# VectorE's 32x32 transposes in place of TensorE's for the attention output, with V copies and maxima moved to ScalarE

**Trace summary.** How to read it: one execution, slowest core, us unless ns; L and a number is a source line. 1 busy time by engine, 2 the same in 40 slices (tenths; PEclk the granted TensorE clock), 3 DMA queues, 4 the chain that set the end, 5 groups by cost and what they waited for, 6 DMA issues and landing times.

```text
span 2336.8 us, 54349 instructions
## 1 busy us (share of the span) xinstructions
PE 2051.3 (88%) x20646; PEld 1549.3 (66%) x20646; DVE 1574.7 (67%) x4516; ACT 1304.9 (56%) x2364; POOL 1114.2 (48%) x1300
## 2 busy tenths in 40 slices
PE   5888898898888898998998886998999999989982
PEld 3565665665666666666666664687878778877872
DVE  3566666666666666666666656267878788877885
ACT  2445445455444545455545543398777767767772
POOL 1024344444344444444444444306666666666676
PEclk8999999999999999999999997999999999999996
DMA  7234534534534534534444434579999999989995
GB/s 270 78 111 149 167 127 149 176 128 144 178 128 139 174 123 143 174 123 149 164 139 159 143 114 154 202 278 326 332 340 330 338 323 343 332 296 344 328 331 176
DMA packets 242065, 486.46 MB, mean 208 GB/s; under 512 B 25873, under 2 KB 125202, under 8 KB 241810
## 3 DMA queue, kind: packets, MB, share of 16 engines
q1 hardware_dynamic: 192658, 348.71, 43.4%
q0 software_dynamic: 49152, 134.28, 17.3%
HBM read 214.98 MB, written 267.91 MB: 207 GB/s over the span
## 4 chain that ended last, share of the span: by engine, by line
PE 58%; DVE 12%; POOL 9%; ACT 8%; DMA 7%; issue 6%; DVEq 0%; POOLq 0%; SPq 0%; ACTq 0%
POOL gb L1023 9%; PE A L478 7%; PE A L400 7%; PE A L517 7%; PE A L604 6%; PE A L427 6%; DMA gb<-yl,idx 5%; PE A L581 5%; PE A L458 4%; PE A L495 4%; PE A L562 3%; DVE ms L776 3%; PE A L536 2%; ACT ot L657 2%; DVE rr L945 2%
## 5 line engine op out<-in xcount | busy, mean ns | idle before, releaser
L1009 POOL DMA_INDIRECT xs<-xn,idx x512 | 500.9, 978 | 608.2 <-DVE idx L881 187.2
L1023 POOL DMA_INDIRECT gb<-yl,idx x512 | 496.2, 969 | 343.9 <-issue 174.5
L648 ACT ACTIVATE pr<-A 128x512 f32<-128x512 f32 x512 | 264.3, 603 | 386.6 <-PE A L482 386.6
L776 DVE TENSOR_REDUCE ms<-A 128x4 f32<-128x512 f32 x512 | 316.7, 680 | 68.6 <-PE A L458 67.5
L945 DVE SCALAR_TENSOR_TENSOR rr<-gb,gate,rr 128x256 f32<-128x256 f32 x512 | 248.6, 486 | 140.0 <-DMA gb<-yl,idx 121.3
L604 PE MATMUL A<-wt,hh 128*128 128x256 f32 x1144 | 240.7, 294 | 3.7 <-DVE hl L925 3.7
L478 PE MATMUL A<-qt,km 32*128 32x128 f32 x4096 | 220.3, 334 | 0.6 <-DVE mt L796 0.6
L517 PE MATMUL A<-wos,ot 128*128 128x256 f32 x512 | 153.5, 425 | 76.4 <-ACT ot L657 76.4
L478 PEld LDWEIGHTS A<-qt,km 32*128 32x128 f32 x4096 | 183.8, 210 | 49.4 <-issue 45.5
L562 PEld LDWEIGHTS A<-ident,xr 128*128 128x128 f32 x1400 | 161.1, 142 | 82.7 <-issue 68.1
L562 PE MATMUL A<-ident,xr 128*128 128x128 f32 x1400 | 185.1, 276 | 34.0 <-DVE xl L914 29.9
(11 more groups left out here) (137 smaller groups left out, 3914.1 us busy)
## 6 DMA issues: line engine op xcount, KB each, us to landing
xs<-empty SPq DMA_DIRECT2D x36, 2048.0 KB, 9.9
xr<-xs SPq DMA_DIRECT2D x143, 512.0 KB, 6.0
yl<-yo SPq DMA_DIRECT2D x143, 512.0 KB, 5.7
xb<-in_x SPq DMA_DIRECT2D x32, 512.0 KB, 11.3
cg<-in_ctx_t SPq DMA_DIRECT2D x32, 512.0 KB, 3.9
yd<-xb SPq DMA_DIRECT2D x32, 512.0 KB, 3.3
x2d<-xn SPq DMA_DIRECT2D x32, 512.0 KB, 3.1
xr<-x2d SPq DMA_DIRECT2D x32, 512.0 KB, 6.1
```

Of the source, the lines that this page charges most:

```text
L648: ac(pr[:, 4 * b:4 * b + 4, :].rearrange("p h s -> p (h s)"), banks[4 + b][:, :], ACT.Exp, scale=SCALE)\
L776: v.reduce_max(ms[n % 2][:, b, 0:4], banks[b][:, :].rearrange("p (h t) -> p h t", h=4), AX.X)\
L1009: q.indirect_dma_start(xs, bass.IndirectOffsetOnAxis(ap=idx[:, n, k:k + 1], axis=0), x2[g % 4][:, i, :], None).then_inc(sent[g % 4], 16)
L1023: q.indirect_dma_start(gb[n % NGB][:, k, :], None, yl[0:(last_page(g) + 1) * RT, :], bass.IndirectOffsetOnAxis(ap=idx[:, n, k:k + 1], axis ...
```

**Timings so far.**

- median of 3 runs: 2343.75 us (2338.73 to 2350.87)
- the profiled execution: 2339.02 us
- its span, first to last instruction: 2336.8 us
- mean granted TensorE clock: 0.959
- attention: first OP to last OP: 55 to about 1440 us

**Task.**

```python
x = x + xattn(layernorm(x), ctx, ctx, Wq, Wk, Wv, Wo)     # x, ctx: (128, 128, 256), 16 heads of 16
x = x + ffn(layernorm(x), ...)                            # 2 shared and 16 routed experts of 128, top 4

# in xattn
scores = einsum('bhse,bhte->bhst', qh, kh) / sqrt(16)
attn = softmax(scores, axis=-1)
out = einsum('bhst,bhtd->bshd', attn, vh).reshape(B, S, E)
return out @ Wo.T
```

**Change tried.** PV's matmuls write another layout, and TensorE's six transposes per sequence go away.

- PV: the heads of a 256-channel half c go to columns 256c to 256c + 255 of bank 5. Head 8c + 2q + e goes to partitions 32q to 32q + 31 and, of each 64 columns, to 32, those with parity e. So a matmul of 128 columns writes four runs of 32 with gaps of 32 between them.
- VectorE transposes the whole bank in 32x32 squares into `osb`; a square then holds 32 tokens by the 32 columns of a head. Reciprocal and multiplication read `osb` in SBUF, write `o`, and a second transpose in 32x32 squares brings `o` into `ot`. Each of the four waits for the one before. OP waits for the last (`ot_ready`).
- OTR and OT are gone on all engines. On VectorE, PV(n) stands where no step of its own was: behind S(n+1) and ahead of OP(n).
- ScalarE takes over the V copies (VA, VB) and the cast of the maxima (MT), and gives up the copies of PV and OT.
- MT moves from bank 5 to bank 7. The third and fourth scatter of a sequence are paced by the fills of MT(n+1) and OP(n).
- LN1 on VectorE gets a wait for its own statistics of the group before.

```diff
...
 
-ATT_BANKS = {"S": [0, 1, 2, 3], "K0": [4], "K1": [6], "Q0": [4], "Q1": [6], "VA": [4], "VB": [6], "PV": [5], "OTR": [7],
-             "MT": [5], "OT": [7], "XT": [1, 2], "XT2": [1, 2], "RL": [1], "RK": [1], "OP": [0], "ST": [4, 5, 6, 7]}
+ATT_BANKS = {"S": [0, 1, 2, 3], "K0": [4], "K1": [6], "Q0": [4], "Q1": [6], "VA": [4], "VB": [6], "PV": [5],
+             "MT": [7], "XT": [1, 2], "XT2": [1, 2], "RL": [1], "RK": [1], "OP": [0], "ST": [4, 5, 6, 7]}
 FFN_BANKS = {"TR": lambda u: [0, 1], "U": lambda r: [2 + r % 2], "DN": lambda u: [4 + 2 * (u % 2), 5 + 2 * (u % 2)]}
...
             out.append(("NA1", g + 2))
-        out += [second, ("OTR", n)]
+        out.append(second)
         if i == 0:
             out.append(("NA2", g - 1))
-        out += [("SC", s + 2), third, ("OT", n), ("SC", s + 3), ("MT", n + 1), ("OP", n), ("ST", n + 1)]
+        out += [("SC", s + 2), third, ("SC", s + 3), ("MT", n + 1), ("OP", n), ("ST", n + 1)]
         out += after
     g = G
     out += [("RK", g - 2), ("R2", g - 2), ("NA2", g - 1), ("XT2", g - 1), ("RL", g - 1), ("R1", g - 1), ("RK", g - 1), ("R2", g - 1)]
     out += [("SC", k) for k in range(TOPK * (B - 2 * GT - 1), TOPK * B)]
     last = {"SC": TOPK * B, "S": B, "MT": B, "ST": B, "VA": 2 * G, "VB": 2 * G}
-    return [(name, n) for name, n in out if 0 <= n < last.get(name, B if name in ("PV", "OTR", "OT", "OP") else G)]
+    return [(name, n) for name, n in out if 0 <= n < last.get(name, B if name in ("PV", "OP") else G)]
 
...
         mt = [sa(f"mt{k}", [P, P], BF16) for k in range(2)]
-        osb = sa("osb", [P, 4, P])
+        osb = sa("osb", [P, 4 * P])
         rd = sa("rd", [P, NH])
...
                 pe.wait_ge(m_lo, n + 1)
-                wait_free(pe, 5, "MT", n)
-                tr(banks[5][:, 0:P], ms[n % 2][:, :, :].rearrange("p b k -> p (b k)"), ident[:, :])\
-                    .then_inc(fill[5], 1)
+                wait_free(pe, 7, "MT", n)
+                tr(banks[7][:, 0:P], ms[n % 2][:, :, :].rearrange("p b k -> p (b k)"), ident[:, :])\
+                    .then_inc(fill[7], 1)
 
             def ST(n):
                 g, i = divmod(n, GT)
-                wait_drained(pe, 5, "MT", n)
+                wait_drained(pe, 7, "MT", n)
                 for b in range(4):
...
                 wait_free(pe, 5, "PV", n)
-                for b in range(4):
-                    wait_drained(pe, 4 + b, "ST", n)
-                    for q in range(4):
-                        h = 4 * b + q
-                        ins = mm(banks[5][32 * q:32 * q + 32, b * P:(b + 1) * P], vp[g % 2][:, i, h, :], pr[:, h, :],
-                                 start=True, stop=True)
+                for c in range(KC):
+                    wait_drained(pe, 4 + 2 * c, "ST", n)
+                    wait_drained(pe, 5 + 2 * c, "ST", n)
+                    for e in range(2):
+                        for q in range(4):
+                            h = 8 * c + 2 * q + e
+                            dst = banks[5][32 * q:32 * q + 32, 2 * c * P:2 * (c + 1) * P].rearrange("p (u e j) -> p e u j", u=4, e=2)
+                            ins = mm(dst[:, e, :, :], vp[g % 2][:, i, h, :], pr[:, h, :].rearrange("p (u j) -> p u j", u=4),
+                                     start=True, stop=True)
                 ins.then_inc(fill[5], 1)
 
-            def OTR(n):
-                wait_drained(pe, 5, "PV", n)
-                wait_free(pe, 7, "OTR", n)
-                for b in range(4):
-                    ins = tr(banks[7][:, b * P:(b + 1) * P], osb[:, b, :], ident[:, :])
-                ins.then_inc(fill[7], 1)
-
-            def OT(n):
-                wait_drained(pe, 7, "OTR", n)
-                flat = o[:, :, :].rearrange("p h d -> p (h d)")
-                for c in range(KC):
-                    ins = tr(banks[7][:, c * P:(c + 1) * P], flat[:, c * P:(c + 1) * P], ident[:, :])
-                ins.then_inc(fill[7], 1)
-
             def OP(n):
-                wait_drained(pe, 7, "OT", n)
+                pe.wait_ge(ot_ready, n + 1)
                 wait_free(pe, 0, "OP", n)
...
             run(ATT, {"K0": K0, "K1": K1, "Q0": Q0, "Q1": Q1, "VA": VA, "VB": VB, "XT": XT, "S": Sc, "MT": MT, "ST": ST,
-                      "PV": PV, "OTR": OTR, "OT": OT, "OP": OP, "XT2": XT2, "RL": RL, "RK": RK})
+                      "PV": PV, "OP": OP, "XT2": XT2, "RL": RL, "RK": RK})
 
...
 
+            def values(n, half, b, stg):
+                g, k = divmod(n, 2)
+                wait_filled(act_e, b, stg, n)
+                ac(vp[g % 2][:, 2 * k + half, :, 0:HD], banks[b][:, 0:E].rearrange("p (h d) -> p h d", h=NH), ACT.Copy)\
+                    .then_inc(drain[b], 1)
+
+            def VA(n):
+                values(n, 0, 4, "VA")
+
+            def VB(n):
+                values(n, 1, 6, "VB")
+
+            def MT(n):
+                wait_filled(act_e, 7, "MT", n)
+                ac(mt[n % 2][:, :], banks[7][:, 0:P], ACT.Copy).then_inc(drain[7], 1)
+
             def XT(g):
...
 
-            def PV(n):
-                wait_filled(act_e, 5, "PV", n)
-                ac(osb[:, :, :].rearrange("p b s -> p (b s)"), banks[5][:, :], ACT.Copy).then_inc(drain[5], 1)
-
-            def OT(n):
-                wait_filled(act_e, 7, "OT", n)
-                ac(ot[:, :, :].rearrange("p c s -> p (c s)"), banks[7][:, 0:E], ACT.Copy).then_inc(drain[7], 1)
-
             def R1(g):
...
             act_e.wait_ge(const_set, 1)
-            run(ATT, {"NA1": NA1, "NA2": NA2, "K0": K0, "K1": K1, "Q0": Q0, "Q1": Q1, "XT": XT, "XT2": XT2, "ST": ST, "PV": PV, "OT": OT, "R1": R1})
+            run(ATT, {"NA1": NA1, "NA2": NA2, "K0": K0, "K1": K1, "Q0": Q0, "Q1": Q1, "XT": XT, "XT2": XT2, "VA": VA, "VB": VB, "MT": MT, "ST": ST, "R1": R1})
 
...
                 dve.wait_ge(x_in[g % 2], 16 * (g // 2 + 1))
+                wait(dve, ln1_mv, g)
                 for i in range(GT):
...
                 ins.then_inc(ln1_mv, 1)
-
-            def values(n, half, b, stg):
-                g, k = divmod(n, 2)
-                wait_filled(dve, b, stg, n)
-                v.tensor_copy(vp[g % 2][:, 2 * k + half, :, 0:HD], banks[b][:, 0:E].rearrange("p (h d) -> p h d", h=NH))\
-                    .then_inc(drain[b], 1)
-
-            def VA(n):
-                values(n, 0, 4, "VA")
-
-            def VB(n):
-                values(n, 1, 6, "VB")
 
...
 
-            def OTR(n):
-                wait_filled(dve, 7, "OTR", n)
-                src = banks[7][:, :].rearrange("p (h w) -> p h w", h=NH)
+            def PV(n):
+                wait_filled(dve, 5, "PV", n)
+                v.transpose(osb[:, :], banks[5][:, :]).then_inc(drain[5], 1)
+                wait_drained(dve, 5, "PV", n)
+                src = osb[:, :].rearrange("p (m w) -> p m w", w=HW)
                 v.reciprocal(rd[:, :], src[:, :, HD]).then_inc(rd_ready, 1)
                 dve.wait_ge(rd_ready, n + 1)
                 v.tensor_tensor(o[:, :, :], src[:, :, 0:HD], rd[:, :].unsqueeze(2).broadcast_to([P, NH, HD]), ALU.mult)\
-                    .then_inc(drain[7], 1)
-
-            def MT(n):
-                wait_filled(dve, 5, "MT", n)
-                v.tensor_copy(mt[n % 2][:, :], banks[5][:, 0:P]).then_inc(drain[5], 1)
+                    .then_inc(o_ready, 1)
+                dve.wait_ge(o_ready, n + 1)
+                v.transpose(ot[:, :, :].rearrange("p c s -> p (c s)"), o[:, :, :].rearrange("p h d -> p (h d)")).then_inc(ot_ready, 1)
 
...
 
-            run(ATT, {"LN1": LN1, "VA": VA, "VB": VB, "S": Sc, "OTR": OTR, "MT": MT, "OP": OP, "LN2": LN2, "RL": RL, "R1": R1,
+            run(ATT, {"LN1": LN1, "S": Sc, "PV": PV, "OP": OP, "LN2": LN2, "RL": RL, "R1": R1,
                       "R2": R2, "WS": WS})
...
                 if at < B - 1:
-                    b, stage, m = ((3, "S", at + 1), (5, "PV", at), (7, "OTR", at), (7, "OT", at))[k]
+                    b, stage, m = ((3, "S", at + 1), (5, "PV", at), (7, "MT", at + 1), (0, "OP", at))[k]
                     wait_filled(pool, b, stage, m)
...
```

More of the change, by code:

```diff
@@ L247, in program @@
         m_hi, m_lo = sem("m_hi"), sem("m_lo")
-        rd_ready, y_ready = sem("rd_ready"), sem("y_ready")
+        rd_ready, o_ready, ot_ready, y_ready = sem("rd_ready"), sem("o_ready"), sem("ot_ready"), sem("y_ready")
         ln2_st, ln2_mv, ln2_ve, ln2_rs, xn2_ready = sem("ln2_st"), sem("ln2_mv"), sem("ln2_ve"), sem("ln2_rs"), sem("xn2_ready")
```

**Effect.** New time over old: 0.976, so faster.

The changed kernel took 2287.11 us (median of 4 runs, 2285.37 to 2288.68) against 2341.74 us for the kernel before beside it: a ratio of 0.976, 95% interval 0.973 to 0.979. That is 54.6 us less; 2268 us was forecast, in a range of 2245 to 2325. The profiled execution took 2285.37 us, with a span of 2283.2 us and a mean granted clock of 0.940 (before: 0.959). The span is 53.6 us shorter.

The account below looks back on a forecast made before the run. TensorE was not full; the wait before OP, behind VectorE's maxima, was taken as the bound. Sequence terms -2, -25, -34, -29 sum to -90 us, clock +14, so -76: median 2268 us, range 2245 to 2325.

Parts of the forecast that it names:

- There is no slack left here: Third sequence of a group: TensorE just ready when the new path ends, both at 1041.73 us.
- The path: VectorE's chain from the subtraction of line 784 (maxima) to OP's start: 1.99 us forecast, against 2.05, 1.76, 3.05, 2.94 before.
- The second and third windows: From second to third and third to fourth sequence's OP: -1.06 and -0.95 us a group, -34 and -29 us in all.
- The first sequence: Path from line 784 to OP in each group's first sequence: 1.99 - 2.05 = -0.06 us, -2 us over 31.
- Where it falls as before, the new path hides it: First OP to second: a clock fall as before costs nothing, since VectorE decides the second sequence; +14 us allowed for other falls.
- PEclk is below 1.00 in the third or fourth windows: Sign that the forecast is wrong: TensorE's mean granted clock lowered in the group's two short windows.
- the later scatters: GpSimd's scatters, paced by MT and OP fills, come up to some 3 us later; feed work nine sequences away.
- the rival on the other side: Two-pass transpose on VectorE: each path grows 0.78 us in some 127 sequences, +99 us, 2367 us; chance 0.16.
- the point of decision: Two-pass rival: extra path time per sequence from which it decides against the gain, put at 76 / 127 = 0.60 us.
- the clock's rival: TensorE starves and its clock falls more often: 90 us instead of 14, 2344 us, halfway 2306; chance 0.14.
- slow PV: PV slowed by writing PSUM in runs of 32 with gaps: at twice its time +35 us, 2303 us; chance 0.06.
- the held cast: No-change rival: a queue such as ScalarE's cast behind normalisations eats the gain, about 0.6 us a sequence, 2344 us; chance 0.06.

Follow-up runs that it names:

- The runs with filled gaps: Changed kernel plus idle matmuls (result unused) ahead of waiting TensorE instructions: 2280.36 us in each group's first sequence, 2266.75 us in first and second.
- the run with the moved statistics: Kernel before, with VectorE's statistics of the second group moved ahead of the first V copies in the prologue: 2337.59 us, ratio 0.9985.

**Why the prediction was right.**

**The bound.** TensorE was not full, and the wait in front of OP decided. Right: the large transpose done twice raised the windows at full clock by 0.75 us for 0.74 us of work, in the second as in the fourth windows (11.98 to 12.72). In the second windows TensorE and VectorE are now level, as "There is no slack left here" had it: matmuls fill 8.51 of 8.57 us, so by this row a faster VectorE alone would win nothing there.

**The price of the transposes.** 0.68 and 0.42 us were taken from the rows of the maximum and the multiplication, 0.708 and 0.445 were measured. The two differ by 263 ns for 256 elements, 1.03 ns each, the slope that the rows of before gave: no second pass. The Trainium skill's figure ("VectorE: DVE Perf Modes", section "The three transpose paths") is for 128x128 bf16; the estimates from it, 0.70 and 0.44, are nearer to the trace than the neighbouring rows.

**The path.** 1.99 us forecast, 2.08 measured in nearly all sequences. Of the 0.09 us, 0.05 are the two transposes, and TensorE started 0.05 us after `ot` where 0.04 was taken; the rest is in the gaps. Over 127 sequences this term is 11 us too small.

**The second and third windows.** Forecast -1.06 and -0.95 us a group, measured at full clock 9.54 - 8.57 = 0.97 and 9.32 - 8.54 = 0.78. The path takes 0.09 of each. In the fourth sequence it is another 0.08 longer (2.16 us), because the subtraction itself, 0.18 us elsewhere, takes 0.25 there; it did so before, and I started the sum from its beginning with 0.09 everywhere. A few windows with a lowered clock and the last group took the rest.

**The first sequence.** Forecast -0.06 us everywhere; in the group shown it was +0.03. In the first 16 groups, where VectorE also prepares expert weights, the window went from 12.72 to 13.04 us in all but the first, +0.3 x 15 = 5 us; in the first it fell from 11.95 to 8.53, which was not looked into. There the path of before was 1.76 us, not 2.05: VectorE came so late that ScalarE had finished its normalisations and copied `ot` at once. The row that I took (2.05) was of a group without that work.

**The clock.** That the clock would fall in more groups was right (28 of 31, was 23). The step "Where it falls as before, the new path hides it" held for few of them: it assumed the fall behind OP, and with the thin stretch longer (3.38 us, of which TensorE waits 1.34 and 1.52 for VectorE) the fall came ahead of it or during it, so that OP itself took 1.36 to 2.08 us in 26 of 31 groups.

```profile
1014.43 0.33 PE L466 MATMUL A<-ident,ms 128*128 128x128 f32 x1 [1.34 <-DVE ms L770]
```

Where OP kept 1.13 us the step held: 11.59 us at clock 0.85. The others are mostly 12.5 to 12.7 us, not 12.68 - 1.18 = 11.5. The stretch itself loses only two of the six transposes (matmuls fill 0.52 us instead of 0.65), not 0.66 us; the other four stood ahead of it. Gross, -25 us were expected from these windows and +14 allowed against it; -5.5 is what came. The runs with filled gaps show that this is the clock: with them these windows sum to 361 us instead of 384, 26.5 us less than before, for the -25. By its own sign ("PEclk is below 1.00 in the third or fourth windows", the two short ones of the earlier trace rows) the clock was also worse than forecast: it fell in three second and three third windows, in none before. In the fourth windows it is lowered in 17 of 31 (6 before), which costs nothing there: with the idle matmuls at full clock they are no shorter, 13.04 and 11.98 us.

**What is covered.** The cast was tried on both engines and costs nothing; only in the second group does ST wait for it behind the normalisations (2.3 us), in the window of 13.15 us shown above. The wait in LN1 stands in the run with the moved statistics too, which is not slower than the kernel before. No run tests the later scatters alone; the path of 2.08 us in 89 of 93 sequences leaves no room for them there. The layout of PV costs nothing: 277 ns per matmul against 276. The Trainium skill ("PSUM — Partial Sum Buffer", section "Specifications (TRN2)") says that any non-contiguous pattern slows matmuls significantly; the trace doesn't agree for runs of 32 four-byte elements.

**What was not seen.** The prologue, -6.4 us, in which the V copies held up statistics. It had no term in the sum and made good a part of the others, which is luck: without it the change would have brought some 48 us, against 76 forecast. That is still inside the range.

**The rivals.** The transposes make one pass, so the rival on the other side did not come. What it said of the path, that any lengthening counts in every sequence, is right, and its price was too low. A second pass over the large transpose alone made the kernel 5% slower than before, not the 1% that both transposes together were to bring, since a longer path also opens gaps in TensorE's work and lowers its clock; the point of decision lies well below 0.60 us per sequence (0.74 us cost 173 us, and 55 us decide). By the path alone it would be 55 / 127 = 0.43 us; how far the clock brings it below that was not measured. Of the clock's rival a part came, of slow PV and of the held cast nothing that the time shows.

**What to carry to other kernels.**

- When work moves off an engine whose clock depends on how busy it is, price the clock too: the relieved engine's next instruction may run at half speed. See whether that instruction is on the path before calling the fall hidden.
- A gap that is filled can hand the fall to the next gap; fill all that are near, and count over all windows before and after. Useful work in the gap would be better than idle matmuls, but an order that looks like it (ST ahead of OP) has to be followed through every list and buffer behind it.
- A path made of the same few instructions in every stage is forecast well from neighbouring rows of equal size. Take its length before from every kind of stage, the first and those with extra work too.

**What the runs showed of the hardware.**

A 32x32-square transpose on VectorE of four-byte data took 708 ns for 128x512 out of PSUM, where the maximum over as many elements took 680, and 445 ns for 128x256 within SBUF, where the multiplication took 420.

TensorE's clock fell from 2.4 to 1.2 GHz behind stretches that were thin, not empty (matmuls in 0.52 of 3.38 us), and OP ran at the lower level (2.08 us for 1.13). Idle matmuls in the same stretches kept it at 2.4 GHz. The Trainium skill ("TensorE: Matmul & The Clock Gate", section "Why this matters for your kernels") says that idle gaps between bursts bring the half clock back; the trace agrees, with two waits of 1.34 and 1.52 us and one matmul of 0.33 us between them. What was unexpected is its price in a kernel that is not bound by TensorE's arithmetic: about 20 us of 2287 in the changed kernel (2266.75 us with the gaps filled), and 91 us of 2460 with a path 0.74 us longer (2368.92 us with the gaps filled).
